# Order of the output transposes and of the second half's first scores in the self-attention of a Perceiver layer

## What was changed

In the first half the transposes of output tile 0 move ahead of the last step's product with v, the scores of steps 8 and 9 move from behind all of group 0's transposes to directly behind that product, and the transposes of tiles 1 to 3 follow them. In the second half the transposes of tiles 4, 5 and 6 move ahead of the last step's product, and those of tile 7 behind "z" of tile 4. Each transpose waits for its own tile's steps instead of for all of the half. ACT's copy of a group's first transposed tile still waits for the half's last product (`pv2_done`), now in both halves. DVE's sum and mean of the third weight move from ahead of step 8's maximum to behind its shift.

```diff
--- before.py
+++ after.py
@@ -873,7 +873,8 @@
         TAIL += [("v", p, "dve") for p in GROUPS[1]]
         TAIL += [("o", p, "act") for p in GROUPS[0]] + [("w", 2, "dve")] + [("z", p, "dve") for p in GROUPS[0]]
         ALONE = len(TAIL)
-        TAIL += [("o", p, "act") for p in GROUPS[1]] + [("z", p, "dve") for p in GROUPS[1]]
+        TAIL += [("o", p, "act") for p in GROUPS[1][0:3]] + [("z", 4, "dve"), ("o", RT - 1, "act")]
+        TAIL += [("z", p, "dve") for p in GROUPS[1][1:4]]
         TAIL += [("x", p, "act") for p in GROUPS[0]]
         for t in range(RT + 2):
             parts = [[(w, (t, n), e) for w, e in (("gate", "act"), ("up", "dve"))] if t < RT else []
@@ -964,8 +965,7 @@
                                            featT[:, k, j * 256:(j + 1) * 256],
                                            start=(k == 0), stop=(k == KC - 1))
             elif kind == "o":
-                if i in (GROUPS[0][0], GROUPS[1][0]):
-                    pe.wait_ge(o2_taken, STEPS // 2 * (i // 4 + 1))
+                pe.wait_ge(o2_taken, STEPS // 2 * (i // 4) + 5 + i % 4)
                 for k in range(KC):
                     mm = pe.transpose(bank[:, k * P:(k + 1) * P], o_sb[:, i, k * P:(k + 1) * P], ident[:, :])
             elif kind == "z":
@@ -1060,7 +1060,8 @@
             def attend(u, fills):
 
                 first, last = STEPS // 2 * u, STEPS // 2 * (u + 1) - 1
-                self_scores(first // 2)
+                if u == 0:
+                    self_scores(first // 2)
                 fill2(pe, *fills[0], 0)
                 for st in range(first, last + 1):
                     if st % 2 and st < last:
@@ -1075,15 +1076,18 @@
             for kind, i, _ in TAIL[RT - 1:SHARED]:
                 fill2(pe, kind, i)
             attend(0, [("v", p) for p in GROUPS[1]])
+            fill2(pe, "o", 0)
             self_weigh(STEPS // 2 - 1)
-            fill2(pe, "o", 0)
+            self_scores(STEPS // 4)
             fill2(pe, "o", 1)
             fill2(pe, "o", 2)
             fill2(pe, "o", 3)
             fill2(pe, "w", 2)
             attend(1, [("z", p) for p in GROUPS[0]])
+            for kind, i, _ in TAIL[ALONE:ALONE + 3]:
+                fill2(pe, kind, i)
             self_weigh(STEPS - 1)
-            for kind, i, _ in TAIL[ALONE:-4]:
+            for kind, i, _ in TAIL[ALONE + 3:-4]:
                 fill2(pe, kind, i)
             fill2(pe, "down", RT - 2, 0)
             fill2(pe, "g", (RT - 1, 0))
@@ -1110,8 +1114,8 @@
                     ins = act.activation(k2[:, :, c], src[:, cc * 256:cc * 256 + 256], ACT.Identity,
                                          bias=bk_c[:, c:c + 1])
             elif kind == "o":
-                if i == 0:
-                    act.wait_ge(pv2_done, STEPS // 2)
+                if i in (GROUPS[0][0], GROUPS[1][0]):
+                    act.wait_ge(pv2_done, STEPS // 2 * (i // 4 + 1))
                 ins = act.activation(oT[i // 4][:, :, half_rows(i)], src.rearrange("p (k c) -> p k c", k=KC), ACT.Copy)
             elif kind == "x":
                 ins = act.activation(hqT[i // 4][:, :, half_rows(i)],
@@ -1329,6 +1333,9 @@
                         dve.wait_ge(turned2, st - 1)
                     dve.tensor_tensor(p2[st % 2][:, :, :], bank, m2[:, st % 2, :].unsqueeze(2).to_broadcast([P, 8, S]),
                                       ALU.subtract).then_inc(shifted2, 1)
+                    if u and st == first:
+                        total_weights(2)
+                        mean_weight(2)
                     if st - first >= 2:
                         take_output2(st - 2)
                     if st - first in (3, 5, 7):
@@ -1341,8 +1348,6 @@
             take_output2(STEPS // 2 - 2)
             dve_empty(dve, "v", RT - 1)
             take_output2(STEPS // 2 - 1)
-            total_weights(2)
-            mean_weight(2)
             attend(1)
             take_output2(STEPS - 2)
             dve_empty(dve, "z", 3)
```

## The program it belongs to

```python
def self_attention(x, wq, bq, wk, bk, wv, bv, wo, bo, rot_cos, rot_sin):
    b, t, m = x.shape                       # 16, 64, 512
    h, d = 16, 32
    q = (x @ wq.T + bq).reshape(b, h, t, d)     # reshape, no transpose
    k = (x @ wk.T + bk).reshape(b, h, t, d)
    v = (x @ wv.T + bv).reshape(b, h, t, d)
    q, k = rope(q), rope(k)                 # one angle for all rows
    p = softmax(q @ k.swapaxes(-1, -2) / sqrt(d))
    o = (p @ v).transpose(0, 2, 1, 3).reshape(b, t, m)
    return o @ wo.T + bo

x = x + cross_attention(layernorm(x), ctx, ctx)      # ctx: (16, 1601, 512)
x = x + self_attention(layernorm(x))
x = x + ffn(layernorm(x))    # bitlinear gate, up, down: rows rounded to 8 bits, weights ternary
```

## Baseline

| | |
|---|---|
| median of 3 runs | 1856.29 us (1855.22 to 1857.21) |
| profiled execution, its own time | 1857.42 us |
| profiled execution, span | 1855.3 us |
| PE busy | 1823.4 us, 98% |
| DVE busy | 1022.1 us, 55% |
| ACT busy | 750.7 us, 40% |
| POOL (GpSimd) busy | 53.6 us, 3% |
| chain that ended last, by engine | PE 95%, DVE 2%, issue 1%, ACT 1% |
| PE busy, DVE busy from 1700 to 1730 us | 28.08 us, 18.58 us |
| PE busy, DVE busy from 1730 to 1760 us | 28.42 us, 27.44 us |
| PE busy, DVE busy from 1760 to 1790 us | 28.73 us, 26.80 us |

### One profiled run, no edit

One profiled execution on the slowest core, in us unless ns is written; L12 is line 12 of the kernel. 1 busy time (PEld: TensorE's weight loads), 2 busy tenths in 40 slices (PEclk: granted clock), 3 DMA queues, 4 the chain that ended last, 5 costly groups with the idle time before them and its releaser, 6 DMA issues.

```text
span 1855.3 us, 46166 instructions
## 1 busy us (share of the span) xinstructions
PE 1823.4 (98%) x20564; PEld 1341.3 (72%) x20564; DVE 1022.1 (55%) x2447; ACT 750.7 (40%) x1147; POOL 53.6 (3%) x45
## 2 busy tenths in 40 slices
PE   7999999999999999999999999999999999999998
PEld 6777777777777777777777777777777776565544
DVE  5454545454555555555546464646454544665886
ACT  4243434343434343434334343434342432435465
POOL 0000000000000000000000000000000001161000
PEclk9999999999999999999999999999999999999999
DMA  7020201010101010101011011101110104434000
GB/s 208 1 72 10 73 2 58 24 58 16 58 22 57 19 46 27 55 28 47 27 47 36 24 50 33 50 24 50 33 50 25 50 4 154 154 115 122 2 17 29
DMA packets 76661, 91.74 MB, mean 49 GB/s; under 512 B 36657, under 2 KB 53041, under 8 KB 74801
## 3 DMA queue, kind: packets, MB, share of 16 engines
q1 hardware_dynamic: 76464, 88.80, 15.4%
HBM read 83.52 MB, written 4.19 MB: 47 GB/s over the span
## 4 chain that ended last, share of the span: by engine, by line
PE 95%; DVE 2%; issue 1%; ACT 1%; DMA 0%; SPq 0%; DVEq 0%
PE PS L380 24%; PE PS L381 21%; PE PS L382 20%; PE PS L456 7%; PE PS L931 6%; PE PS L439 6%; PE PS L479 6%; PE PS L962 3%; PE PS L1005 1%; PE PS L1024 0%; PE PS L1055 0%; DMA c_raw<-in_ctx 0%; PE PS L1036 0%; PE PS L997 0%; DVE prob L670 0%
## 5 line engine op out<-in xcount | busy, mean ns | idle before, releaser
L380 PE MATMUL PS<-c_hi,wk_hi 128*128 128x512 f32 (+2 forms) x1024 | 375.8, 367 | 9.6 <-DVE c_lo L1677 9.6
L381 PE MATMUL PS<-c_lo,wk_hi 128*128 128x512 f32 (+2 forms) x1024 | 355.9, 348 | 0.0
L382 PE MATMUL PS<-c_hi,wk_lo 128*128 128x512 f32 (+2 forms) x1024 | 352.6, 344 | 0.1
L541 ACT ACTIVATE kT<-PS,bk_col 128x512 f32<-128x512 f32 (+2 forms) x176 | 111.3, 633 | 534.8 <-PE PS L382 534.8
L380 PE MATMUL PS<-wv_hi,c_hi 128*128 128x512 f32 x768 | 314.5, 410 | 0.6 <-DVE kT L543 0.6
L670 DVE CUSTOM_DVE_ANT_0 prob<-PS,nmask,nmax 128x402 f32<-128x402 f32 x384 | 221.2, 632 | 155.8 <-issue 155.8
L381 PE MATMUL PS<-wv_lo,c_hi 128*128 128x512 f32 x768 | 304.8, 397 | 0.0
L382 PE MATMUL PS<-wv_hi,c_lo 128*128 128x512 f32 x768 | 301.2, 392 | 0.0
L380 PEld LDWEIGHTS PS<-c_hi,wk_hi 128*128 128x128 f32 x1024 | 193.0, 188 | 114.1 <-issue 53.8
L599 ACT ACTIVATE prob<-prob,nmax 128x1608 f32<-128x1608 f32 x128 | 208.4, 1632 | 18.1 <-DVE nmax L670 18.1
L382 PEld LDWEIGHTS PS<-c_hi,wk_lo 128*128 128x128 f32 x1024 | 193.5, 189 | 23.1
(11 more groups left out here) (195 smaller groups left out, 1826.4 us busy)
## 6 DMA issues: line engine op xcount, KB each, us to landing
c_raw<-in_ctx SPq DMA_DIRECT2D x31, 1024.0 KB, 5.3
c_raw<-in_ctx SPq DMA_DIRECT2D x16, 644.0 KB, 4.8
c_raw<-in_ctx SPq DMA_DIRECT2D x18, 512.0 KB, 4.2
raw<-in_w_gate SPq DMA_DIRECT2D x2, 2048.0 KB, 10.2
raw<-in_w_up SPq DMA_DIRECT2D x2, 2048.0 KB, 8.2
raw<-in_w_down SPq DMA_DIRECT2D x2, 2048.0 KB, 8.4
pair_raw<-in_ctx SPq DMA_DIRECT2D x16, 128.0 KB, 3.2
x_n<-in_x SPq DMA_DIRECT2D x1, 2048.0 KB, 12.4
```

The costliest lines, as they stand in the source:

```text
L380: pe.matmul(psum, lh, rh, start=(i == 0), stop=False)
L381: pe.matmul(psum, lh, rl, start=False, stop=False)
L382: last = pe.matmul(psum, ll, rh, start=False, stop=(i == n - 1))
```

## Forecast, written ahead of the run

The tail was taken as PE-bound during self-attention steps, then bound by DVE with ACT to the first rounded feed-forward tile. Join gain 1.1 offset division delay 1.0; layernorm 0.9 later less 0.2 gave +0.7: 1857.0 us, range 1855.3 to 1858.3.

## On the chip

Change in run time: +0.15%.

| | before | after |
|---|---|---|
| median of 22 runs each | 1857.05 us (1854.44 to 1859.33) | 1859.33 us (1855.75 to 1863.09) |
| ratio after / before, 95% interval | | 1.0015 (1.0009 to 1.0020) |
| profiled execution, its own time | 1857.42 us | 1857.91 us |
| profiled execution, span | 1855.3 us | 1855.8 us |

A forecast was written before the change was run, and what follows sets the result against it.

The forecast's parts named there:

- The join lets step 8 start 1.1 us earlier: At the join of the self-attention's halves: earlier scores fill some PE waits, so step 8's transposes start about 1.1 us earlier.
- The last division comes 1.0 us later within the sequence: End of the second half: three tiles' transposes ahead of the last product delay it and DVE's last division about 1.0 us.
- The root's table load is held by ACT's copy of tile 7, so the layernorm comes 0.9 us later: After the last step: the copy waits behind "z" of tile 4, delaying the square root's table load and layernorm 0.9 us.
- 0.2 us return because "z" of tile 7 no longer holds DVE: After the layernorm's delay: 0.2 us comes back, as DVE is no longer held up by "z" of tile 7.
- Sum +0.7 us: Whole kernel: the delay left after the 0.2 us return reaches the end, making it 0.7 us slower.
- PE idled 1.27 us for DVE ahead of the first g transposes, so PE's early finish there buys nothing: First feed-forward tile: DVE waited for ACT and PE idled 1.27 us for DVE, so PE's early finish gains nothing.

## Looking back

### Why the prediction was right in the order of the waits and too low in the time

**The main cause.** What the change does to the end of the second half costs 1.85 us, and the join gives back at most 1.35 us. With the second half's part alone the kernel took 1859.57 us against 1857.31 us before (ratio 1.0016, 1.0007 to 1.0025); with the first half's part alone 1857.23 us (ratio 0.9996). The fixed remainder is +0.5 us, against the +0.7 us forecast. What the forecast lacked are two events that add to it in part of the executions: PE's granted clock falls to half for a while (1.7 us lost), and PE stops in the scores of step 8 (the join's 1.35 us gone). By the mean granted clock of each execution, the changed kernel had 28 such drops in 34 executions, the kernel before 24 in 77; the excess of 0.51 at 1.7 us is an estimated 0.9 us. The stop was in three of six traces that have the new join, an estimated 0.7 us. With the 0.5 us this makes 2.1 us; the medians differ by 2.28 us. One traced execution of the changed kernel had neither and was 0.5 us longer than before from the v copy to the last row tile, another had both and was 3.57 us longer, which is 0.51 + 1.37 + 1.68 within 0.01 (146.64 and 149.70 us against 146.13 us).

Point by point:

- *The join lets step 8 start 1.1 us earlier.* The mechanism was right, and the size a little small: the first trace gained 1.35 us up to step 10. But the gain was taken as certain, and this is one of the two steps that failed: in three of six traces with the new join PE stopped for 0.79 to 1.06 us behind the same score matmul, and 1.1 to 1.4 us was lost. With the first half's part alone, which should have gained all of it, the kernel took 1857.23 us against 1857.31 us. The trace of the kernel before already had two such stops in the cross-attention (0.82 us at 891 us, 0.56 us at 1176 us), so a chance for one more could have been forecast.
- *The last division comes 1.0 us later within the sequence.* Right: 0.80 us, as three tiles' transposes now stand ahead of the last product.
- *The root's table load is held by ACT's copy of tile 7, so the layernorm comes 0.9 us later.* Right, a little too large. Counted from the last division the root comes 1.23 us later (6.55 us instead of 5.32). Measured from the v copy, the root is (9.93 + 24.03 + 6.55) less (11.28 + 23.23 + 5.32), 0.68 us later. With tile 7 turned ahead of "z" of tile 4 the 1.23 us came back entirely. The Trainium skill, in ScalarE: Activation LUTs, section What ACT_TABLE_LOAD costs, puts a table load at about 1283 ns; the trace agrees, 1.28 us.
- *0.2 us return because "z" of tile 7 no longer holds DVE.* Right, 0.16 us: DVE's last two additions to x_res took 1.28 us instead of 1.46.
- *Sum +0.7 us.* The trace without either event gives +0.51 us. The sum was right for that execution and too small for the median of 22, which is +2.28 us. That it fits this closely is in part luck: the join gave 0.25 us more than forecast and the last division came 0.2 us less late, but the root's wait behind the division was 0.2 us longer (1.23 instead of about 1.0 us).
- *PE idled 1.27 us for DVE ahead of the first g transposes, so PE's early finish there buys nothing.* This is the other step that failed, and by the estimates above the dearer one. The earlier finish turned the wait of 1.27 us into one of 2.31 us, and its price was set to zero. In the changed kernel's second trace the granted clock was 1.00 through the wait, fell to 0.50 behind it, while PE was the bound again, and the stretch to the last row tile took 82.24 us instead of 80.57. That such drops come more often in the changed kernel is shown by their counts (28 in 34 executions against 24 in 77); that this wait brings them is likely and not shown. The range, up to 1858.3 us, left no room for such an event nor for the stop at the join, and the median of the 22 runs, 1859.33 us, lies 1.0 us above it.

What stays open is how often each event comes, and what brings the drops. On a second chip the changed kernel took 1857.85 us against 1857.15 us (ratio 1.0003, 0.9993 to 1.0013), which is near the 0.7 us forecast. With the wait filled by unused matmuls the traces had no drop behind it, but the times (ratios 1.0007 and 1.0004) are too close to the unfilled kernel's to show the gain, and by the mean clock there was still at least one drop in 12 of their 23 executions. With the wait of the kernel before lengthened to 2.36 us and nothing else in the order changed, the time did not move (ratio 1.0001, 0.9992 to 1.0010); its 11 executions had 8 drops, the 21 of the kernel before on that chip 5. But the first half's part alone, where the wait is the short one of 1.27 us, had 7 drops in 11.

### What to carry to other kernels

Before a transpose is moved ahead, ask which in-order engine copies it and what stands behind that copy: here ACT's copy of one tile held a table load, and with it the next stage, by 1.2 us. An engine that arrives earlier at a wait it must sit out has gained nothing, and TensorE may pay for the longer pause with its clock when it becomes the bound again, so shorten the chain that ends the wait, not the work ahead of it. When the fixed terms of a sum are below 1 us in 1857 us, forecast the chance events in their size too: look in the trace of before for stops with no releaser and for drops of the clock, count the drops by the mean clock of each execution, and compare traces by stretches between the same instructions: those repeated within 0.02 us where whole times differed by 5 us.

### What the runs showed of the hardware

- TensorE's granted clock went from 1.00 to 0.50 (2.4 to 1.2 GHz) behind a wait of 2.3 us in some executions and not in others of the same kernel. Three times the loss was the same: 1.65 to 1.69 us of the last stretch. The Trainium skill, in TensorE: Matmul & The Clock Gate, section What's actually happening, has only these two levels, and the traces agree: the stretches of 2 us that lie wholly in a drop show 0.50. The clock fell after PE had started to work again, not within the wait.
- A wait of 2.3 us is not needed for it. A drop of the same size (1.7 us of clock missing) came at 1675 to 1685 us in three of eleven traces, two of them of kernels with only one of the change's halves, at the start of the self-attention. There PE waits 1.36 us for ACT in every trace, the kernel before's too, and works again before the clock falls. Behind the wait of 1.27 us ahead of the first g transposes none came in three traces.
- An execution's mean granted clock counts these drops: 1.000, 0.999 and 0.998 in the profiled executions with none, one and two. One drop more went with 1.7 us more time in the executions of the kernel before (1858.5 and 1856.8 us).
- PE stopped for 0.79 to 1.06 us with no releaser behind the 50th matmul of step 8's scores, in three of six traces where these scores stand directly behind the last product, and never in the five traces where they stand behind the transposes and start 3.5 us later. Similar stops stand in the cross-attention of all eleven traces, two to five in each, one of them in a stretch with a DMA share of 0.00. That it is always the same matmul fits a limit in the supply of instructions: the Trainium skill, in Runtime: NRT & Kernel Launch, section Instruction fetch mechanics, says that an engine's instructions are refilled in blocks of 16 KiB and that crossing a boundary is mostly hidden. The profile of the kernel before agrees on the size of a block: its instruction queue moved 162 packets, 2.65 MB together, which is 16.4 kB each. No run here shows that such a boundary lies at this matmul, and no experiment was made on it.
